# Mamba block with feed-forward on eight cores: loads of x in halves, second norm's small work one step later

### What is the reference?

```python
x_dbl = einsum('bld,kd->blk', x, x_proj_w)            # 128 + 16 + 16 columns
delta = softplus(einsum('blr,dr->bld', x_dbl[..., :128], dt_proj_w) + dt_proj_b)
dae   = exp(delta * A);  dbx = delta * Bm * x         # [b, l, d, n], n = 16
state = dae * state + dbx                             # scan over l
y     = sum_n(state * Cm) + x * D_param
x     = layernorm(x + y)
out   = einsum('bln,nk->blk', x, weight) * scale
out   = out * tanh(|out|) / (|out| + EPS)             # then a clip of the norm at 0.99
x     = layernorm(x + out)                            # the second norm
```

### What was edited?

Each of the 12 loads of x for chunks 1 to 3 becomes two DMAs of half the size, at two steps of their own; the semaphore counts follow. The squares of the second norm go from offset 3 to 4, the small operations from 4 to 5, GpSimd's normalisation and store from 5 to 6. GpSimd's sum stays at offset 1 but stands ahead of `tile_u` in the step.

```diff
--- before.py
+++ after.py
@@ -75,9 +75,9 @@
 
 S_BC = 82
 S_DU = 106
-S_XQ = (48, 56, 64, 76)
-
-S_XQ0 = (26, 33, 47, 75)
+S_XQ = ((45, 48), (53, 56), (61, 64), (73, 76))
+
+S_XQ0 = ((19, 26), (33, 40), (47, 54), (74, 76))
 
 X_PARTS = (((0, 4, "xq0"),), ((0, 4, "xq1"),), ((0, 2, "xq2"), (2, 4, "xg")),
            ((0, 2, "xq3"), (2, 3, "xh"), (3, 4, "xh2")))
@@ -126,6 +126,11 @@
 def n_last(name):
 
     return ROWS_LAST.index(name) + 1
+
+
+def n_x(c):
+
+    return 16 + 32 * c
 
 
 def n_arow(c, name):
@@ -637,6 +642,9 @@
                 s.gpsimd_cmul(e, k - 1)
             if k in (2, 4, 20):
                 s.diag_c(e, 0, {2: 1, 4: 2, 20: 3}[k])
+            hit = r2_at(k, 1)
+            if hit:
+                s.gpsimd_r2(e, *hit)
             if p == 4 and j + 2 < NJ:
                 s.tile_u(e, j + 2)
             if p == 6 and NDT <= j + 2 < NJ:
@@ -646,18 +654,16 @@
                     if k == S_CAST + SUM_GAP * g + at:
                         s.gpsimd_cast(e, g, q)
             for q in range(4):
-                if c + 1 < NCH and st == (S_XQ if c > 0 else S_XQ0)[q]:
-                    s.gpsimd_x(e, c + 1, q)
+                for half, at in enumerate((S_XQ if c > 0 else S_XQ0)[q]):
+                    if c + 1 < NCH and st == at:
+                        s.gpsimd_x(e, c + 1, q, half)
             if c + 1 < NCH and st >= STEPS - NP:
                 s.diag_b(e, c + 1, st - (STEPS - NP), S["diag"])
             if 1 <= c < NCH and st + 1 in TP:
                 s.diag_c(e, c, TP.index(st + 1))
             if 1 <= c <= LAST:
                 s.token_values(e, c - 1, st)
-            hit = r2_at(k, 1)
-            if hit:
-                s.gpsimd_r2(e, *hit)
-            hit = r2_at(k, 5)
+            hit = r2_at(k, 6)
             if hit and (hit[1] < NTB - 1 or hit[0] == LAST - 1):
                 s.gpsimd_norm(e, *hit)
             if c > 1 and st == S_NORM3:
@@ -675,14 +681,15 @@
                     in_=s.wsw_d[g, :, q * 4:q * 4 + 4, :]
                     ).then_inc(done, 16)
 
-    def gpsimd_x(s, e, c, q):
+    def gpsimd_x(s, e, c, q, half=0):
         S = s.sem
         if c * 4 + q >= 6:
             e.wait_ge(S["d_mm"], (c * 4 + q - 6) * 4 + 4)
         j = (c * NDT + q * 4) % 24
         xin = s.xT_d.rearrange("(dt p) l -> p dt l", p=128)[
             :, q * 4:q * 4 + 4, c * TL:(c + 1) * TL]
-        parts = X_PARTS[q] if c == 0 else ((0, 4, "xq%d" % q),)
+        parts = X_PARTS[q] if c == 0 else (
+            (2 * half, 2 * half + 2, "xq%d" % q),)
         for lo, hi, done in parts:
             e.dma_start(out=s.x_b[:, j + lo:j + hi, :], in_=xin[:, lo:hi, :]
                         ).then_inc(S[done], 16)
@@ -692,7 +699,7 @@
         c, dt = divmod(j, NDT)
         e.wait_ge(S["sp_ln"], j + 1)
         if dt % 4 == 0:
-            e.wait_ge(S["xq%d" % (dt // 4)], (c + 1) * 16)
+            e.wait_ge(S["xq%d" % (dt // 4)], n_x(c))
         if j >= 2:
             e.wait_ge(S["ut%d" % (j % 2)], j // 2 * 16)
         e.tensor_tensor(s.u_b[:, j % 2, :], s.delta[:, j % 3, :],
@@ -1010,7 +1017,7 @@
             if st == S_BC:
                 e.wait_ge(S["sp_exp"], k // NP + 3)
                 for q in range(4):
-                    e.wait_ge(S["xq%d" % q], (c + 2) * 16)
+                    e.wait_ge(S["xq%d" % q], n_x(c + 1))
             for dt in range((st - S_BC) * 4, (st - S_BC) * 4 + 4):
                 s.bc_mm(e, c + 1, dt)
         if c + 1 < NCH and S_DU <= st < S_DU + 4:
@@ -1481,10 +1488,10 @@
             act(s.eT[:, tb, :], s.eT[:, tb, :], AF.Copy,
                 scale=t("ff")[:, tb:tb + 1],
                 accum_out=t("r2sum")[:, tb:tb + 1]).then_inc(S["fe"], 1)
-        if r2_at(k, 3):
-            s.scalar_r2sq(e, *r2_at(k, 3))
         if r2_at(k, 4):
-            c, tb = r2_at(k, 4)
+            s.scalar_r2sq(e, *r2_at(k, 4))
+        if r2_at(k, 5):
+            c, tb = r2_at(k, 5)
             col = slice(tb, tb + 1)
             n = n_a2(c, tb)
             after_row(c, "bq", tb)
```

### What did one profiled run look like?

How to read it: one execution, slowest core, us unless ns; L and a number is a source line. 1 busy time by engine, 2 the same in 40 slices (tenths; PEclk the granted TensorE clock), 3 DMA queues, 4 the chain that set the end, 5 groups by cost and what they waited for, 6 DMA issues and landing times.

```text
span 1210.5 us, 28745 instructions; the slowest of 8 cores (1203.3 to 1210.5 us)
## 1 busy us (share of the span) xinstructions
PE 939.3 (78%) x9076; PEld 600.4 (50%) x9076; DVE 1155.2 (95%) x608; ACT 977.4 (81%) x1718; POOL 942.9 (78%) x688
## 2 busy tenths in 40 slices
PE   4565666766689998766689998767669999688992
PEld 0444444544455555444456555445445555455551
DVE  1999899999999999999999999999999999999966
ACT  1677677777788899999878899998978789999945
POOL 2999778786997677689998777678999667679940
PEclk9588789899999999889889999888789999899996
DMA  8699999987787696546688698555597666459996
GB/s 116 94 137 132 151 131 124 138 122 119 142 145 146 141 173 107 90 101 135 108 177 174 138 164 142 76 107 105 115 174 170 154 128 141 77 127 215 200 180 177
DMA packets 370898, 166.25 MB, mean 137 GB/s; under 512 B 337072, under 2 KB 354832, under 8 KB 369216
## 3 DMA queue, kind: packets, MB, share of 16 engines
q1 hardware_dynamic: 349936, 132.47, 59.3%
q0 software_dynamic: 20816, 31.96, 16.5%
HBM read 83.55 MB, written 25.23 MB: 90 GB/s over the span
## 4 chain that ended last, share of the span: by engine, by line
DVE 26%; issue 21%; ACT 19%; PE 13%; POOL 12%; DMA 6%; SPq 2%; ACTq 1%; DVEq 0%; POOLq 0%
DVE h L1711 25%; ACT dae_x L1306 10%; ACT dae_x L1304 4%; POOL g L724 4%; PE pb L1057 3%; POOL r_b L825 3%; PE pa L977 3%; DMA hT<-h 2%; DMA out<-r_b 2%; DMA x_b<-xT 1%; PE pb L956 1%; POOL r_b L839 1%; POOL u_b L698 1%; PE pb L939 1%; PE pb L937 1%
## 5 line engine op out<-in xcount | busy, mean ns | idle before, releaser
L1711 DVE TENSOR_TENSOR_SCAN h<-dae_x,pa 128x1024 bf16<-128x1024 f32 x512 | 1117.0, 2264 | 10.5 <-DMA hT<-h 4.1
L724 POOL TENSOR_TENSOR g<-h,C_rep 128x1024 bf16<-128x1024 bf16 x294 | 623.4, 2127 | 173.3 <-DVE h L1711 165.7
L977 PE MATMUL pa<-diagB,uT 128*128 128x128 bf16 x4096 | 365.9, 232 | 220.0 <-DVE h L1711 215.1
L1304 ACT ACTIVATE dae_x<-delta,c_A 128x512 f32<-128x512 bf16 x512 | 367.1, 717 | 155.4 <-DVE h L1711 153.9
L977 PEld LDWEIGHTS pa<-diagB,uT 128*128 128x128 bf16 x4096 | 271.6, 103 | 385.7 <-issue 370.5
L1306 ACT ACTIVATE dae_x<-delta,c_A 128x511 f32<-128x511 bf16 x512 | 361.6, 706 | 0.0
L1057 PE MATMUL pb<-r_b,w_sl 128*128 128x512 bf16 x768 | 197.6, 379 | 0.0
L956 PE MATMUL pb<-diagC,hT 128*128 128x128 bf16 x1728 | 151.0, 238 | 10.0 <-DMA hT<-h 10.0
L956 PEld LDWEIGHTS pb<-diagC,hT 128*128 128x128 bf16 x1728 | 125.6, 108 | 32.5 <-issue 22.4
L937 PE MATMUL pb<-g,eye_b 128*128 128x512 bf16 x296 | 124.1, 419 | 1.6 <-POOL g L724 1.6
L939 PE MATMUL pb<-g,eye_b 128*128 128x512 bf16 x296 | 122.6, 414 | 0.0
(11 more groups left out here) (197 smaller groups left out, 750.4 us busy)
## 6 DMA issues: line engine op xcount, KB each, us to landing
w_sl<-wbf SPq DMA_DIRECT2D x64, 512.0 KB, 4.6
out<-r_b POOLq DMA_DIRECT2D x12, 1024.0 KB, 5.5
wbf<-wsw POOLq DMA_DIRECT2D x64, 128.0 KB, 5.8
x_b<-xT POOLq DMA_DIRECT2D x14, 512.0 KB, 7.2
C_rep<-bcscr SPq DMA_DIRECT2D x20, 256.0 KB, 4.7
hT<-h SPq DMA_TRANSPOSE x216, 3.9
out<-diagB SPq DMA_DIRECT2D x4, 512.0 KB, 5.1
w_sl<-wbf SPq DMA_DIRECT2D x3, 384.0 KB, 3.9
```

What stands on the lines that cost most here:

```text
L724: e.tensor_tensor(s.g[:, g % NG, :, :], s.h[:, p, :, :], s.c_rep(p), ALU.mult).then_inc(S["cmul"], 1)
L977: mm = e.matmul(s.ps_b[:, k % 2, n, tb * 128:(tb + 1) * 128], s.uT[:, j % 2, tb, :], s.diagB[:, p, tb, n, :], start=True, stop=True, skip_ ...
L1304: e.activation(s.dae_x[:, k % 3, 0, :], s.delta[:, j % 3, :], AF.Exp, scale=s.c_A[:, n:n + 1])
L1711: e.tensor_tensor_scan(s.h[:, p, :, :].rearrange("p n t -> p (n t)"), s.dae_x[:, k % 3, :, :].rearrange("p n t -> p (n t)"), s.ps_b[:, k % ...
```

### How long did it take before?

| | before |
|---|---|
| median of 3 runs | 1212.13 us |
| the profiled execution, time | 1212.11 us |
| its span (slowest core, 7) | 1210.5 us |
| spans of cores 0 to 7 | 1207.2, 1204.3, 1206.1, 1205.0, 1207.7, 1203.3, 1204.5, 1210.5 us |
| granted TensorE clock of the cores | 0.912 to 0.922 |
| VectorE busy | 1155.2 us, 95% of the span |
| ScalarE, GpSimd, TensorE busy | 81%, 78%, 78% |
| scans (L1711) | 512, mean 2264 ns, 1117.0 us of busy time together |
| idle of VectorE before scans | 10.5 us |

### What did the forecast say?

The prediction took VectorE's scans to bound the kernel from about 36 to 1160 us. From 1212.1 us it took 1.6 us for the second norm and 1 us for the loads of x: about 1209.6 us, range 1206.8 to 1213.0.

### Faster or slower?

The kernel needs nearly the same time, 0.27% more.

The kernel with the change takes 1213.84 us (median of 22 runs), against 1210.97 us for the kernel before in the same comparison (22 runs): a ratio of 1.0027, with a 95% interval of 1.0018 to 1.0036. It is slower by about 3 us. The ratio is formed without the executions in which the cores of one die show a lower granted clock and take over 1% longer (1240.89 and 1252.98 us; before, 1240.67).

A forecast was written before the change was run, and what follows sets the result against it.

The forecast's parts named there:

- The scans bound the kernel and only their idle time can be won: VectorE's scans, about 36 to 1160 us: they give nothing back themselves; only idle time between them can, 10.5 us on core 7.
- The squares a step later end ScalarE's wait and take 1.6 us off: Second norm, chunk 2: ScalarE no longer waits for GpSimd's sum, decay-factor gaps of 1.07 and 0.53 us go; 1.6 us off.
- The later store costs nothing on the path, as GpSimd waits for scans elsewhere: GpSimd's queue: the later store and twelve more DMA issues add nothing on the path, as GpSimd has waits for scans elsewhere.
- The strongest way to slower: Second norm: sum waits for the store's buffer, GpSimd's late products stop scans 1 to 2 us at several blocks; 1215.5 us, slower 0.11.
- Halves of x take the jam of transposes away, worth 1 us: Core 7, 115 to 134 us: half loads shorten the queue delaying transposes of h; of 5.7 us of gaps, 1 counted.

### Why was the prediction wrong?

The prediction said 1209.6 us in a range of 1206.8 to 1213.0, with a chance of 0.49 for faster and 0.11 for slower. The kernel took 1213.84 us against 1210.97 us: slower by 0.27%, and outside the range. The main cause is the wait for the store. The change starts the store of a normalised block a step of 2.2 us later, but leaves the next block's sum, which writes the same buffer, at its step and even puts it ahead of `tile_u` there. GpSimd then waits 2.9 to 9.3 us a core for the store where it waited at most 0.6 us, the squares on ScalarE wait for the sum, the decay factors queue behind the squares, and the scans stop. With the norm's part of the change alone the ratio was 1.0027; with the squares late but the store at its old step 0.9988; with the store yet another step late 1.0122; and with the whole change but a quarter of the store's bytes 0.9986, where the same cut in the kernel before gave 0.9995.

- **The scans bound the kernel and only their idle time can be won.** Right for the scans, whose busy time is 1117.0 us before and 1117.4 us after. But more than the time between them could be lost: the end behind the last scan grew too, as told below.
- **The squares a step later end ScalarE's wait and take 1.6 us off.** The mechanism is right, and the rows show half of the size. With only the squares late, the sum ahead of `tile_u` and the store at its step, ScalarE stood 1.0 to 1.3 us a core before the squares, not 8.0 to 8.7. The two gaps of the scans between 780 and 900 us, 1.07 and 0.53 us, became about 0.5 us together, and of this gain of 1.1 us the last chunk took 0.3 us back. The time itself fell by 1.5 us, with an interval from 0.1 to 2.9 us, so it does not tell the two sizes apart. In the changed kernel the gain did not arrive, as the squares waited up to 3.2 us on the late sum: between 780 and 900 us it has 1.4 us of gaps on the mean core, against 1.6 us before.
- **The later store costs nothing on the path, as GpSimd waits for scans elsewhere.** This is the step that failed. The slack that counts is not GpSimd's idle time over the span but the time from the store's issue to the next sum. In the kernel before it was 6.9 to 8.0 us at the nine pairs of a store and a next sum, while the stores on the slowest core took up to 7.1 us to land: next to nothing was left to give. In the changed kernel it is 4.9 to 6.0 us at six of the nine, and where it is 4.9 us GpSimd waits every time, for 0.8 to 3.0 us. The later store takes about 2.1 us of it at these six. At the second pair of each chunk `tile_u` stood between store and sum as well, and the sum's new place takes that 1.1 us too.
- **The strongest way to slower: the sum waits for the store, GpSimd's lag of products stops the scans, 1215.5 us.** The prediction saw the wait and gave it too little weight. The path behind it was another: the scans stop not for GpSimd's products but for ScalarE's decay factors, which stand behind the squares (gaps of 1.13, 0.48 and 2.07 us on core 5 at the fourth blocks).
- **What the prediction left out: the end of the kernel.** The fourth block's sum and normalisation stand just ahead of the last products, so GpSimd finished these 2.1 to 2.5 us after the last scan, not 0.14 to 0.16 us, and the operation on the mean started 6.2 to 6.5 us after that scan on seven cores instead of 5.3, about 1.2 us later. With the shorter store it was 5.3 us again on six cores. On core 5 it was 8.8 us. The further 2.3 us there are a transpose of h that took 9.6 us to land, against at most 6.4 us in the same stretch on that core before; TensorE waited 2.46 us for it. It was issued 0.4 us before the fourth block's store; that this store delays it is not shown.
- **Halves of x take the jam of transposes away, worth 1 us.** The jam moved. The gaps between 90 and 150 us fell from 1.3 to 0.1 us on the mean core, and gaps of 1.0 us on the mean core, up to 4 us on one, came between 150 and 250 us. The prediction took the early gap for core 7's alone; core 4 stood 4.2 us there in the same execution. Which core is hit varies from profile to profile. With the halves alone the ratio was 1.0006 (0.9984 to 1.0029), so neither the gain nor a loss is shown.

On the mean core of the profiled execution the gaps at the second norm rose by 0.5 us (2.5 to 3.0) and the end by 1.4 us (5.3 to 6.7), so more of the loss is at the end than in the gaps. With the norm's part alone, over all its executions, the mean core took 1.4 us more than in the kernel before. The metric is the slowest core, though, and the waits are uneven: with the norm's part alone the gaps at the second norm were 7.0 us on core 5 and about 2 us on six others, and the slowest core took 2.9 us more. The two worst cores were 4 and 5, also in the changed kernel's profile. Why neighbours are slow together is not shown by these runs.

What the new place of the sum ahead of `tile_u` does by itself was not tried. It was both in the kernel that gained and in the one that lost, so it does not explain the difference between them. But it is not free: it takes 1.1 us of the distance from store to sum at the second pair of each chunk, and so has a share in the wait that no run separates.

The Trainium skill says in "DMA: Bandwidth & Descriptors", section "Anatomy of one DMA — SWDGE (gpsimd) path", that a DMA's semaphore is raised only once the write is confirmed, and that this makes up most of a fixed 2 us, to which the time for the bytes is added. The runs agree in kind: a quarter of the bytes cut the median landing on core 5 from 6.6 to 4.8 us and not to a quarter of it. By that page's fit, 2.0 us and bytes over 436e3, an estimate is 4.4 us for the whole store; the changed kernel's trace has medians of 5.2 to 6.6 us over the cores and up to 9.5 us, and the measured landing is what decides whether a step is enough.

### What carries over to other kernels?

Before a store is moved later, find who reuses its buffer, and compare the time from the store's issue to that next writer with the slowest landing in the trace and not with the median: here distances of 6.9 to 8.0 us stood against landings of 5.5 us in the median and 7.1 us at the longest, and one step was too much. In this kernel the gain could be had without moving the store: the same squares a step later with the store unmoved ran at 0.9988. And where the slowest of eight cores is the metric, read all eight: with the norm's part alone the mean core lost 1.4 us, the slowest 2.9 us.

### What did the runs show of the hardware?

- VectorE's product of 1,024 elements per partition took 0.69 us on every core of the kernel before, where GpSimd's last product ends with the scans, and 2.48 to 2.90 us in the changed kernel, where GpSimd's last product runs 2.1 to 2.5 us beyond them: VectorE's ends 0.55 us after GpSimd's on all eight cores. The Trainium skill tells in "Trainium Architecture — The Big Picture", section "What this means for kernel authors", of a port pair that the two engines share as an exclusive lock; the trace agrees for this product. The scans show no such effect: they take 2.26 us each in the mean, while GpSimd is busy for 78% of the span.
- A store of 1 MB took from 4.4 to 9.5 us to land, both on one core (core 2) of the changed kernel's profiled execution, and from 4.5 to 7.2 us over the cores of the kernel before. A 256 KB one took from 2.7 to 7.3 us in the changed kernel with the shorter store. The spread is larger than a step of the pipeline.
